# Special segments worked out in steps between the bands, and one loop for what is left

### What is the reference?

```python
k = jnp.clip(counts.astype(jnp.int32), None, K2)          # 1 for nearly every pixel
patches = ...                                             # the 3x3 neighbours of x
sim = jnp.einsum('bchw,bcjhw->bjhw', xn, pn)              # cosine with each neighbour
order = jnp.argsort(-sim, axis=1)
sel = (rank < k)                                          # the k most similar ones
w = jnp.exp(sim_sorted) * sel
w = w / (w.sum(axis=1, keepdims=True) + 1e-08)
output = jnp.einsum('bcjhw,bjhw->bchw', patches_sorted, w)
enhanced = output + nx                                    # nx: group norm of x
ffn = w2 @ relu(w1 @ enhanced + b1) + b2
return enhanced + ffn
```

### Which lines change?

For the first three pairs the first eight segments are no longer a loop of their own. The steps of a round (`products`, `norms`, `similarities`, `ranks`, `weights`, `aggregate`, `special_output`, with their counterparts on TensorE, ScalarE and SyncE) stand in the slots 29 to 34 after the pair's own start, between the steps of the bands. What a pair has beyond eight segments, and all segments of the last pair, go into a list in device memory; one loop behind the last slot, `all_special`, works it off. To that end the four pairs' pixels lie in one tile `x_all`, and the maps and the output in memory run over all pairs. The segment's own pixels are copied to `x_sp` by eight activations of ScalarE (before, VectorE read them from the pair's buffer). Several tiles that shared storage with `wrep` get their own, and other PSUM banks are used.

```diff
@@ SyncE
+            def store_list(q):
+                done = SLOTS if q < PAIRS - 1 else 0
+                sp.wait_ge(lst_ok, q + 1)
+                sp.wait_ge(list_out, 16 * 2 * (q + 1))
+                base = sp.value_load(runs[0:1, 1:2], min_val=0, max_val=LIST - NSEG)
+                sp.dma_start(list_i_d[0, :, bass.ds(base, NSEG - done)], st_i[0:2, done:NSEG]).then_inc(list_out, 16)
+                sp.dma_start(list_f_d[0, :, bass.ds(base, NSEG - done)], st_f[2:4, done:NSEG]).then_inc(list_out, 16)
+            def all_lists():
+                sp.wait_ge(wtok_ok, AHEAD + LAST)
+                sp.wait_ge(list_out, 16 * 2 * (PAIRS + 1))
+                sp.wait_ge(kmap_out, 16 * PAIRS)
+                sp.dma_start(lists, list_i_d).then_inc(list_in, 16)
+                sp.wait_ge(list_in, 16)
+                rounds = sp.value_load(runs[0:1, 0:1], min_val=1, max_val=NSEG // SLOTS * PAIRS)
+                with sp.Fori(0, rounds) as i:
                     for slot in range(SLOTS):
-                        px = sp.value_load(lst[0:1, bass.ds(i * SLOTS + slot, 1)], min_val=0, max_val=PX - SEG)
+                        at = sp.value_load(lists[0:1, 0, bass.ds(i * SLOTS + slot, 1)], min_val=0, max_val=PAIRS * PX - SEG)
...
+                        sp.dma_start(counts_b[slot * SEG:(slot + 1) * SEG, :], kmap_d[bass.ds(at, SEG), :]).then_inc(counts_in, 16)
+                    sp.dma_start(place_b[:], list_f_d[:, :, bass.ds(i * SLOTS, SLOTS)].broadcast_to([P, 2, SLOTS])).then_inc(place_in, 16)
...
-                if at_slot(s, MAPS + 4) is not None:
-                    special(at_slot(s, MAPS + 4))
+                if early(s, LISTED + 5) is not None:
+                    store_special(early(s, LISTED + 5))
+            all_lists()
@@ ScalarE
+            def patches(batch, at, scale, bias):
+                for slot in range(SLOTS):
+                    ins = nc.scalar.activation(patch[:, slot], x_all[:, bass.ds(at[slot] + X0 - W - 1, 3 * W)].rearrange(
+                        "p (r w) -> p r w", w=W)[:, :, 0:SEG + 2], ACT.Identity, bias=bias, scale=scale)
+                ins.then_inc(r_act, 1)
+                for slot in range(SLOTS):
+                    nc.scalar.activation(x_sp[:, slot * SEG:(slot + 1) * SEG], x_all[:, bass.ds(at[slot] + X0, SEG)],
+                                         ACT.Identity, bias=b_both)
@@ VectorE, in the slots
+                if at_slot(s, LISTED) is not None:
+                    listed(at_slot(s, LISTED))
+                if early(s, LISTED + 1) is not None:
+                    products(early(s, LISTED + 1), svr[:, early(s, LISTED + 1), 2:3], link)
+                if early(s, LISTED + 2) is not None:
+                    norms(early(s, LISTED + 2), link)
+                if early(s, LISTED + 3) is not None:
+                    weights(early(s, LISTED + 3), link)
+                if early(s, LISTED + 4) is not None:
+                    aggregate(early(s, LISTED + 4), link)
+                if early(s, LISTED + 5) is not None:
+                    special_output(early(s, LISTED + 5))
                 if n is not None:
                     link(weighted(n, 0))
...
+                if early(s, LISTED + 2) is not None:
+                    similarities(early(s, LISTED + 2), link)
...
+                if early(s, LISTED + 2) is not None:
+                    ranks(early(s, LISTED + 2), link)
...
-                if at_slot(s, MAPS + 4) is not None:
-                    listed(at_slot(s, MAPS + 4))
-                    special(at_slot(s, MAPS + 4))
+            all_special()
@@ TensorE, in the slots
+                if early(s, LISTED + 1) is not None:
+                    take(SMALL)
+                    patch_dots(early(s, LISTED + 1))
+                    read[SMALL] = (r_dve, early(s, LISTED + 1) * 6 + 3)
+                if early(s, LISTED + 3) is not None:
+                    take(TURN)
+                    take(SMALL)
+                    spread_weights(early(s, LISTED + 3))
+                    read[TURN] = read[SMALL] = (r_dve, early(s, LISTED + 3) * 6 + 6)
+                if early(s, LISTED + 4) is not None:
+                    take(SMALL)
+                    second_special(early(s, LISTED + 4))
+                    read[SMALL] = (r_done, AHEAD + early(s, LISTED + 4) + 1)
+            all_special()
```

More of the change, by code:

```diff
@@ L58 @@
 for _name, _w in [("ident", P), ("group", P), ("selz", 12), ("grid", NT * 2), ("blk", 32), ("hash_hi", 32),
-                  ("hash_lo", 32), ("tri", H), ("pair", H), ("iota", NSEG), ("place", 2 * SPR), ("one", 1),
+                  ("hash_lo", 32), ("tri", H), ("pair", H), ("iota", NSEG), ("place", 4 * SPR), ("entry", PAIRS), ("one", 1),
                   ("order", SPR), ("lower", GEN * GEN)]:
@@ L98, in constants @@
     first = h[:, None] * W + np.arange(SPR) * SEG
-    put("place", np.concatenate([first, first % W], 1))
+    put("place", np.stack([first, 0 * first, first, first % W], 2).reshape(H, -1))
+    q = np.arange(PAIRS)
+    put("entry", np.stack([q * PX, q, 0 * q, 0 * q]))
     put("one", np.ones((P, 1)))
@@ L153, in offset_bands, with early @@
     return (i,) if i < LAST else ()
+def early(s, offset):
+    q = at_slot(s, offset)
+    return q if q is not None and q < PAIRS - 1 else None
 def inside_all(i):
@@ L193, in program @@
         blk_bf = sb("blk_bf", [P, 32], BF16)
-        xb = [sb(f"xb{k}", [P, X0 + PX + 2 * W]) for k in range(XBUFS)]
+        x_all = sb("x_all", [P, X0 + PAIRS * PX + 2 * W])
+        xb = [x_all[:, q * PX:(q + 1) * PX + X0 + 2 * W] for q in range(PAIRS)]
         g_band = sb("g_band", [P, BPX])
@@ L357, in _ @@
             sp.wait_ge(pool_zero, 5)
+            for d in (list_i_d.bitcast(F32), list_f_d):
+                sp.dma_start(d.rearrange("o a (p c) -> (o a p) c", c=C), zero_rows[:, :]).then_inc(list_out, 16)
             for q in range(PAIRS):
@@ new lines, in load_counts, with store_special @@
+            def load_counts(q):
+                sp.wait_ge(lst_ok, q + 1)
+                sp.wait_ge(kmap_out, 16 * (q + 1))
+                for slot in range(SLOTS):
+                    at = sp.value_load(lst[0:1, slot:slot + 1], min_val=0, max_val=PAIRS * PX - SEG)
+                    sp.dma_start(counts_b[slot * SEG:(slot + 1) * SEG, :], kmap_d[bass.ds(at, SEG), :]).then_inc(counts_in, 16)
+            def store_special(q):
+                sp.wait_ge(r_done, AHEAD + q + 1)
+                for u in range(2):
+                    sp.wait_ge(y_out[u], AHEAD + 16 * pair_rows(q, u))
+                for slot in range(SLOTS):
+                    at = sp.value_load(lst[0:1, slot:slot + 1], min_val=0, max_val=PAIRS * PX - SEG)
+                    sp.dma_start(out_d[:, bass.ds(at, SEG)], y_sp[:, slot * SEG:(slot + 1) * SEG]).then_inc(y_fix, 16)
@@ L454, in _ @@
                     store_counts(at_slot(s, MAPS + 3))
+                if early(s, LISTED) is not None:
+                    load_counts(early(s, LISTED))
+                if at_slot(s, LISTED) is not None:
+                    store_list(at_slot(s, LISTED))
                 if a and a[0] >= WHOLE and a[0] % BANDS == 1:
@@ L484, in _ @@
             nc.gpsimd.memset(patch[:], 0.0).then_inc(pool_zero, 1)
-            for k in range(PAIRS - 1):
-                nc.gpsimd.memset(xb[k][:, 0:X0], 0.0).then_inc(pool_zero, 1)
-                nc.gpsimd.memset(xb[k][:, X0 + PX:], 0.0).then_inc(pool_zero, 1)
+            nc.gpsimd.memset(x_all[:, 0:X0], 0.0).then_inc(pool_zero, 1)
+            nc.gpsimd.memset(x_all[:, X0 + PAIRS * PX:], 0.0).then_inc(pool_zero, 1)
             pool.wait_ge(table_zero, 16 * 4 * PAIRS)
@@ new lines, in squares, with norm_seeds @@
+            def squares(batch):
+                act.wait_ge(r_dve, batch * 6 + 1)
+                act.wait_ge(lst_ok, 1)
+                for dy in range(3):
+                    ins = nc.scalar.activation(split_pixels(gsq[:, 3 * dy:3 * dy + 3]), windows(dy), ACT.Square)
+                ins.then_inc(r_act, 1)
+            def norm_seeds(batch):
+                act.wait_ge(r_dve, batch * 6 + 3)
+                nc.scalar.activation(rn[:, 1], rn[:, 0], ACT.Ln, scale=LN_SHIFT).then_inc(ln_r, 1)
+                act.wait_ge(ln_r, batch + 1)
+                nc.scalar.activation(rn[:, 2], rn[:, 1], ACT.Exp, scale=-0.5).then_inc(r_act, 1)
@@ new lines, in exponents, with relu_special, first_patches @@
+            def exponents(batch):
+                act.wait_ge(r_dve, batch * 6 + 4)
+                nc.scalar.activation(sel[:, 0], sim[:, :, :], ACT.Exp).then_inc(r_act, 1)
+            def relu_special(batch):
+                act.wait_ge(r_pe, batch * 4 + 3)
+                for im in range(2):
+                    ins = nc.scalar.activation(hid_sp[:, im, :], ps[:, TURN + im, 0:P], ACT.Relu, bias=b1)
+                ins.then_inc(r_act, 1)
+            def first_patches(q):
+                act.wait_ge(lst_ok, q + 1)
+                act.wait_ge(pool_zero, 9)
```

(159 more changed lines are left out.)

273 lines of the change are left out of this document (99 added, 174 removed).

### What did one profiled run look like?

How to read it: one execution, slowest core, us unless ns; L and a number is a source line. 1 busy time by engine, 2 the same in 40 slices (tenths; PEclk the granted TensorE clock), 3 DMA queues, 4 the chain that set the end, 5 groups by cost and what they waited for, 6 DMA issues and landing times. The chain is left out here.

```text
span 1075.6 us, 16973 instructions
## 1 busy us (share of the span) xinstructions
PE 665.2 (62%) x5663; PEld 407.5 (38%) x5663; DVE 740.6 (69%) x1702; ACT 424.1 (39%) x714; POOL 452.7 (42%) x417
## 2 busy tenths in 40 slices
PE   0542486667677897886882678876558575356233
PEld 0331255455444454553442445443434111321022
DVE  4227668966899997999983599999356646344434
ACT  0430333223345574655452245553306454315210
POOL 5005667777777577677461077776000000000000
PEclk9985588898889898999885688987659766657655
DMA  5485875557746556556341033442000010000100
GB/s 173 113 211 151 253 176 147 149 152 222 207 128 172 131 143 179 142 147 178 94 124 30 9 118 115 123 121 87 14 3 27 26 46 28 14 3 38 36 1 2
DMA packets 177610, 113.82 MB, mean 106 GB/s; under 512 B 156676, under 2 KB 157060, under 8 KB 177524
## 3 DMA queue, kind: packets, MB, share of 16 engines
q1 hardware_dynamic: 153716, 60.02, 21.0%
q0 software_dynamic: 19200, 52.45, 17.0%
q10 hardware_dynamic: 4608, 0.26, 0.3%
HBM read 67.42 MB, written 40.73 MB: 101 GB/s over the span
## 5 line engine op out<-in xcount | busy, mean ns | idle before, releaser
L499 POOL DMA_INDIRECT gat<-table,idx_i x400 | 439.0, 1097 | 294.3 <-issue 115.2
L1324 PE MATMUL ps<-wring,conv_lhs 128*64 128x320 f16 (+1 forms) x2880 | 237.7, 324 | 0.0
L1324 PEld LDWEIGHTS ps<-wring,conv_lhs 128*64 128x64 f16 x2880 | 174.5, 120 | 70.6 <-issue 26.7
L832 DVE TENSOR_TENSOR gat<-gat,wgt 128x1280 f32<-128x1280 f32 x80 | 119.2, 1489 | 25.8 <-DMA gat<-table,idx_i 24.1
L546 ACT ACTIVATE wsplit<-gat 128x640 f16<-128x640 f32 x40 | 29.5, 736 | 247.8 <-DVE gat L840 247.8
L1356 PE MATMUL ps<-d_band,cst 128*32 128x320 f32 x160 | 72.6, 543 | 72.6 <-ACT d_band L575 27.5
L591 ACT ACTIVATE hid<-ps,b_gain 128x320 f32<-128x320 f32 x160 | 74.7, 517 | 47.2 <-issue 44.5
L1346 PE MATMUL ps<-hid,w_lhs 128*64 128x320 f32 x320 | 76.1, 560 | 16.2 <-DVE pos L792 13.0
L1302 PE MATMUL ps<-ident_h,wsplit 128*128 128x128 f16 x400 | 37.9, 258 | 73.0 <-DVE wsplit L848 72.9
L1337 PE MATMUL ps<-xb,w_gain 64*128 64x320 f32 x320 | 75.8, 554 | 9.4 <-ACT hid L591 6.8
L782 DVE TENSOR_TENSOR zband<-ps,zband 64x640 f16<-64x640 f32 x40 | 33.2, 830 | 59.0 <-ACT zband L538 51.4
(11 more groups left out here) (253 smaller groups left out, 1087.6 us busy)
## 6 DMA issues: line engine op xcount, KB each, us to landing
table<-tok SPq DMA_DIRECT2D x160, 160.0 KB
xb<-x SPq DMA_DIRECT2D x16, 800.0 KB, 7.0
y<-e_band SPq DMA_DIRECT2D x40, 320.0 KB
gat<-table,idx_i POOLq DMA_INDIRECT x400
xb<-zband SPq DMA_DIRECT2D x60, 35.0 KB
zmoved<-zband SPq DMA_DIRECT2D x60, 35.0 KB
sums<-m_band SPq DMA_DIRECT2D x120, 5.0 KB
wrep<-sums SPq DMA_DIRECT2D x12, 50.0 KB
```

The lines of the kernel that those rows point to most:

```text
L499: pool.indirect_dma_start(gat[:, u, t, im, :], None, tables[q][:, :], bass.IndirectOffsetOnAxis(ap=idx_i[:, b * TILES + t, im:im + 1], axi ...
L832: return nc.vector.tensor_tensor(g, g, wb, ALU.mult)
L1324: ins = nc.tensor.matmul(ps[im * C:(im + 1) * C, CONV + k, lo * W:hi * W], conv_lhs[:, a, t, :], wring[:, im, first - 1 + dy + lo:first - ...
```

### What were the times without the change?

| | before |
|---|---|
| time, median of 3 runs | 1075.82 us (1073.61 to 1078.04) |
| the profiled execution: time, span | 1077.42 us, 1075.6 us |
| busy: TensorE, VectorE, ScalarE, GpSimd | 62%, 69%, 39%, 42% of the span |
| VectorE busy between 620 and 740 us | 114.05 of 120 us |
| last round: first patch, first mask, end | 1035.24, 1040.89, 1075.3 us |
| last round: issue of the eight count loads | 9.13 us |

### Faster or slower?

The edit saved 4.8% of the run time.

The changed kernel takes 1023.51 us (median of 8 runs, 1022.02 to 1027.07) against 1075.43 us before. The ratio is 0.9519 with a 95% interval of 0.9502 to 0.9537: 52 us faster. The forecast was 998 us, with a range of 966 to 1026 us.

The account below looks back on a forecast made before the run. The prediction took waiting, not an engine, as the bound: serial chains between engines and transfers while no band moves. Its sum was 1076 - 128 + 42 + 9 = 999 us; it predicted 998 us, range 966 to 1026 us.

Parts of the forecast that it names:

- The stops cost 128 us: Special-segment rounds of the first three pairs, where no band moves: about 43, 45 and 40 us, 128 us in all, go away.
- 42 us of work come back: Steps moved into band slots: 17 us for pair 0, 10 each for pairs 1 and 2, 5 for ScalarE copies and in-order queues.
- The end grows by 9 us: Last round: list goes through memory and back, masks wait for a transfer behind eight count loads; estimated 9 us longer.
- Each step's wait holds its whole slot: Rival: in-order engines merely cut the 128 us latency into pieces; about 1085 us; chance 0.03 for slower by over 0.5%.

### Why the forecast of the gain held, and its size did not

**The main cause of the result** is that the three stops are gone: the kernel before with the first three rounds left out took 949.5 us instead of 1074.7, so the stops alone were worth 125.2 us (that kernel still lists the segments). Of that, 60.0 us came back as steps in the slots (the changed kernel takes 1023.5 us, and 963.5 us without the steps), and 14.0 us as the longer end and what else the change adds: 1074.7 - 125.2 + 14.0 + 60.0 = 1023.5 us. This account closes by itself, since its terms are differences of the same runs.

**"The stops cost 128 us": right.** The gaps in the stores of bands, less one ordinary slot each, told it; the 125.2 us of the stops alone, without the listing, bear it out. Bands did not catch up behind a stop: the nine slots behind the first one took 137.2 us with it and 136.7 us without.

**"42 us of work come back": this is the term that was mis-sized; it was 60.0 us.** The forecast gave 17 us to the first pair, the busy time of VectorE, and 10 us to each of the next two, where VectorE has idle time and the slots are chains of waits. ScalarE's copies and the in-order queues together got 5 us for all three rounds, and TensorE's products nothing. Cut one at a time, VectorE's steps were worth 23.6 us, ScalarE's fetches and copies 21.6 us and TensorE's products 14.4 us: VectorE's share was less than the 37 us of the first three figures, and the other two were what was missing. The chain of waits was seen; what was wrong was its price. That the three sum to 59.6 us, nearly the whole, is partly luck: by single profiles they make 14.4 of 20.8 us for the first pair, 21.5 of 21.1 for the second and 22.3 of 17.5 for the third, so it is not shown that they don't overlap.

The mechanism: once the gathers are done, a band's slot is a chain from matmul to ReLU to matmul to VectorE, and an engine works on what stands ahead of the next link first. TensorE stood idle 5.9 and 8.2 us for one ReLU that stood behind the address fetches and sixteen copies of ScalarE, an engine that is busy only half of the time. With the fetches gone and the copies replaced by two, the ReLU came right behind them and that wait was gone. By the profiles the ten slots of the second pair cost 21.1 us more with the steps than without, and the five of the third 17.5 us, not 12 each. In those slots about half of VectorE's time came back: cutting 11.3 and 11.5 us of its work gave 5.8 and 6.6 us. For the first pair, among the gathers, where VectorE was busy 136.8 of 146 us, the forecast was right that nearly all of it returns (11.0 of the 11.7 us cut). Its total of 17 us and a share of the 5 is near the 20.8 us measured, but in part by luck: VectorE's part was smaller than 17 us, and other parts made up for it.

Part of it is a PSUM bank: pixel sums of the bands, the listing and steps of the special segments used one bank, and TensorE waited 4.6 and 3.4 us until VectorE's aggregate step was through with it, and 2.7 and 3.8 us for the listing. With these moved to banks that are idle by then, the kernel took 1011.9 us, 11.6 us less. Not all of this belongs to the 60 us, since the kernel without the steps still waits 6.2 us for the listing; and the waits for the aggregate also go when VectorE's steps are cut, so they are counted in its 23.6 us too. So the order on the queues and the shared bank both take part; how much of the 60 us a better order alone would save was not tried.

A possible third part, TensorE's clock, is one that no run separates. In the ten slots of the second pair the granted clock was 0.70 with the steps and 0.75 without, and TensorE was busy 13.8 us longer, of which 9.4 us were the steps' own matmuls. In the five of the third pair it was 0.71 both times, and TensorE was busy 9.4 us longer, less than the 11.5 us of the steps' own.

The Trainium skill, in "Perfetto Trace Analysis", section "Identifying the Most-Contended Engine", calls the engine with the highest occupancy the most contended one and says to optimize it first; TensorE it judges by other measures than the time of its matmuls. As a guide to where added work is cheap, the traces here do not bear it out: in the ten slots behind the second stop, without the steps, ScalarE was busy 61.5 of 118 us and VectorE 76.6, yet ScalarE's fetches and copies cost more there than VectorE's steps (9.1 against 5.8 us, single profiles), though cutting them took only 3.6 us off its busy time, against 11.3 us of VectorE's. The same page of the Trainium skill, section "Optimization Strategy", says that the same gap, repeated on the engine that should be saturated, can mean that there is too little SBUF or PSUM for the next tile. The case here is near to that but not the same: idle banks were there, and using them gave the 11.6 us.

**"The end grows by 9 us": right in size; which part weighs was left open.** It grew by 9.4 us (72.5 to 81.9 us behind the last band's store). The forecast named two causes without a price for each. One, that the masks now wait for a transfer behind eight others, hardly counted: they came 0.9 us later after the first patch than before. The other was nearly all of it: the way of the list out to memory and back, with the fetching of the addresses from it, took 11.5 us where it had been 2.1. The remainder of the 14.0 us, some 4 to 5 us in the slots, was not isolated, and the forecast had no term for it.

**"Each step's wait holds its whole slot", the way to 1085 us:** did not come about, but in amount it was half true: 60 of 125 us came back.

### What carries over to other kernels?

Here work that was moved from a stop into the slots of a pipeline cost what it put ahead of the link that others wait for, on each engine's queue, and not what the busiest engine had left. Where the slots are a chain without a full engine, give the steps of every engine a price: here three engines had parts of 14 to 24 us. Look for the instruction behind the step on the same queue and for who waits for it, and keep the step's buffers (here a PSUM bank) apart from those that the pipeline turns over in every slot. A stop in which everything waits is still worth removing: here 52 of its 125 us were kept.

### What did the runs show of the hardware that was not expected?

The same 36 small matmuls of a step, 18 products and 18 norms, took 4.6 us for the second pair and 8.0 us for the third. Windows of the changed kernel over the two (stretch, length, busy us of TensorE, its weight loads, VectorE, ScalarE and GpSimd with their instructions, then the granted clock, the DMA share and GB/s), and the instructions in its timeline:

```profile
768.00:773.00 5.00, 5.00 (x44) 4.73 (x42) 1.52 (x5) 1.64 (x2) 0.00 (x0) 0.91 0.17 66
900.00:909.00 9.00, 9.00 (x42) 8.24 (x40) 3.16 (x8) 3.30 (x5) 0.00 (x0) 0.50 0.10 39
```

```profile
768.33 2.17 PE L1540 MATMUL ps<-cst,prod 128*128 128x2 f32 x18
...
770.36 2.41 PE L1542 MATMUL ps<-cst,wrep 128*128 128x2 f32 x18
...
900.74 4.00 PE L1540 MATMUL ps<-cst,prod 128*128 128x2 f32 x18
...
904.61 3.98 PE L1542 MATMUL ps<-cst,wrep 128*128 128x2 f32 x18
```

The granted clock was 0.91 of 2.4 GHz in the first window and 0.50, which is 1.2 GHz, in the second. A wait that a step causes on one engine can make the work behind it on TensorE dearer: behind the wait of 5.9 us for ScalarE's fetches and copies, the band's next four matmuls took 1.44 us, and 0.81 us in the kernel without these fetches and copies, where that wait is gone. But the longer wait of 8.2 us some 5 us ahead of the third pair's products does not by itself explain their 8.0 us. With VectorE's steps cut, TensorE waited 8.3 us in the same place, and the products took 2.17 us and the norms 2.90; with the other banks it waited 8.2 us, and they took 2.17 and 3.62 us. What kept the clock down in the changed kernel stays open.

Fetching eight addresses held ScalarE for about 3 us without showing as busy time: 3.2 and 2.9 us ahead of the copies, in which it waited for nothing that the profile shows. With the fetches and copies left out, that idle time is gone too. An address that is read at run time has a cost that the busy shares don't tell.
